# Three output stores under way in place of two, and every sixth store in three transfers

**Trace summary.** The page is one execution under the profiler, slowest core; times in us unless marked ns, Lnnn a source line. Parts: engine busy times, 40 slices in busy tenths (PEclk is TensorE's granted clock), DMA queues, the critical chain, the costliest instruction groups (busy, mean ns, idle before and its releaser), DMA issues.

```text
span 122.3 us, 1280 instructions; the slowest of 8 cores (120.8 to 122.7 us)
## 1 busy us (share of the span) xinstructions
PE 79.1 (65%) x440; PEld 40.5 (33%) x440; DVE 78.3 (64%) x156; ACT 10.7 (9%) x17; POOL 0.7 (1%) x6
## 2 busy tenths in 40 slices
PE   0002289799998989899899999999998850000000
PEld 0000045344444535445364463554554410000000
DVE  0000007779898898989999999999999991000000
ACT  4000010110110101011010010110110000000000
POOL 2000000000000000000000000000000000000000
PEclk9999999999999999999999999999999998555555
DMA  2999999999999988999999799999989999998994
GB/s 35 295 274 319 324 332 318 318 337 427 379 356 330 340 319 369 379 340 353 343 332 350 311 395 356 348 343 343 358 348 345 350 350 343 366 358 324 366 361 197
DMA packets 6261, 40.77 MB, mean 333 GB/s; under 512 B 624, under 2 KB 624, under 8 KB 6256
## 3 DMA queue, kind: packets, MB, share of 16 engines
q1 hardware_dynamic: 6256, 40.70, 93.9%
HBM read 8.19 MB, written 32.51 MB: 333 GB/s over the span
## 4 chain that ended last, share of the span: by engine, by line
DVE 33%; PE 29%; DMA 10%; issue 9%; SPq 1%; ACT 1%; DVEq 0%
DVE stage L256 26%; PE slot L207 23%; DMA x_sb<-x 10%; DVE stage L247 7%; PE turn_bank L191 6%; ACT xT L173 1%; SPq L129 1%; SPq L125 0%; DVEq L239 0%
## 5 line engine op out<-in xcount | busy, mean ns | idle before, releaser
L207 PE MATMUL slot<-w_raw,xT 64*128 64x448 f32 (+12 forms) x376 | 69.9, 489 | 7.1 <-DVE stage L256 4.0
L256 DVE TENSOR_TENSOR stage<-slot,x_sb 128x448 f32<-128x448 f32 (+12 forms) x124 | 52.9, 484 | 20.2 <-PE slot L207 19.6
L207 PEld LDWEIGHTS slot<-w_raw,xT 64*128 64x128 f32 x376 | 33.6, 190 | 37.0 <-issue 15.3
L247 DVE TENSOR_TENSOR stage<-slot,x_sb 128x960 f32<-128x960 f32 (+7 forms) x32 | 29.4, 919 | 2.8 <-PE slot L207 2.6
L191 PE MATMUL turn_bank<-ident,x_sb 128*128 128x128 f32 x64 | 11.2, 296 | 13.9 <-DMA x_sb<-x 13.9
L173 ACT COPY xT<-turn_bank 128x512 f32<-128x512 f32 x16 | 9.4, 586 | 80.5 <-PE turn_bank L191 80.5
L191 PEld LDWEIGHTS turn_bank<-ident,x_sb 128*128 128x128 f32 x64 | 6.9, 145 | 21.8 <-issue 16.8
L173 ACT ACT_TABLE_LOAD x1 | 1.3, 1283 | 0.7 <-PEq L304 0.7
L159 POOL TENSOR_SCALAR_AFFINE_SELECT ident<-ident 128x128 f32<-128x128 f32 x1 | 0.3, 294 | 0.2 <-POOL ident L157 0.2
L157 POOL MEMSET ident<- 128x128 f32 x1 | 0.2, 205 | 0.3 <-POOLq L304 0.3
L304 POOL MEMSET const-bfloat16-1.0<- 128x1 bf16 x1 | 0.1, 102 | 0.0
## 6 DMA issues: line engine op xcount, KB each, us to landing
out<-stage SPq DMA_DIRECT2D x32, 992.0 KB, 5.8
x_sb<-x SPq DMA_DIRECT2D x4, 1008.0 KB, 11.5
w_raw<-w SPq DMA_DIRECT2D x1, 2976.0 KB, 20.2
w_raw<-w SPq DMA_DIRECT2D x2, 496.0 KB, 6.9
```

The lines of the kernel that those rows point to most:

```text
L207: nc.tensor.matmul(slot[number % SLOTS][:, half * BANK:half * BANK + (q - p) * E], stacked[half * D:(half + 1) * D, g, s % 2, :], w_raw[ha ...
L247: done = nc.vector.tensor_tensor(bass.AP(out_a.tensor, out_a.offset, [out_a.ap[0], ((b - a) * E, 2), (E, n), (1, E)]), slot[number % SLOTS ...
L256: done = nc.vector.tensor_tensor(stage[:, s % STAGES, a * E:(a + q - p) * E].rearrange("b (p e) -> b p e", e=E), slot[number % SLOTS][:, h ...
```

**Timings so far.**

| what | before |
|---|---|
| time, median of 3 runs | 124.0 us (123.77 to 124.3) |
| the profiled execution's own time | 124.12 us |
| its span, slowest core (core 5) | 122.7 us |
| spans of the eight cores | 120.8 to 122.7 us |
| TensorE busy (the page, of a core with a span of 122.3 us) | 79.1 us (65%) |
| VectorE busy (the page) | 78.3 us (64%) |
| DMA moved | 40.77 MB, 333 GB/s mean: 8.19 MB read, 32.51 MB written |
| stores | 32 of 992.0 KB, 5.8 us each from issue to landing |

**Task.**

```python
# r_feature_emb: (2048, 32, 64) f32, bilinear_W: (496, 64, 64) f32
i_idx, j_idx = jnp.triu_indices(32, k=1)        # 496 pairs of fields
v_i = feature_emb[:, i_idx, :]
v_j = feature_emb[:, j_idx, :]
proj = jnp.einsum('bpd,pde->bpe', v_i, bilinear_W)
return proj * v_j                               # (2048, 496, 64) f32
```

**Modification.**

`IN_FLIGHT` goes from 2 to 3: SyncE waits for store s - 3 before it issues store s. Every sixth store (s = 5, 11, 17, 23, 29) is issued as three transfers: rows 0 to 111, rows 112 to 126, and row 127 in sixteen pieces of 496 bytes. Each of the three adds 16 to the semaphore of its stage buffer, so the waits for a landed store add up the transfers of all stores of that buffer so far.

```diff
--- before.py
+++ after.py
@@ -41,7 +41,10 @@
     TURN_BANKS = 2
     XT_PAIRS = 5
     STAGES = 16
-    IN_FLIGHT = 2
+    IN_FLIGHT = 3
+    QUEUES = 16
+    EVEN_ROWS = ROWS - QUEUES
+    EASED = 6
     FIRST_WS = 2
     W_COLS, CHUNK_COLS = w.shape[2], out.shape[2]
 
@@ -79,6 +82,14 @@
 
     UNITS = 3
 
+    def transfers(s):
+
+        return 3 if s % EASED == EASED - 1 else 1
+
+    def landed(s):
+
+        return 16 * sum(transfers(b) for b in range(s % STAGES, s + 1, STAGES))
+
     def halves_through(half, s, k):
 
         return sum(half == h for b in range(s + 1) for j in range(UNITS if b < s else k + 1)
@@ -144,13 +155,24 @@
                 if s >= IN_FLIGHT:
 
                     f = s - IN_FLIGHT
-                    sp.wait_ge(stored[f % STAGES], 16 * (f // STAGES + 1))
+                    sp.wait_ge(stored[f % STAGES], landed(f))
                 sp.wait_ge(unit_done, UNITS * (s + 1))
-                sp.dma_start(out_v[c, t, :, :], stage[:, s % STAGES, :]).then_inc(stored[s % STAGES], 16)
+                if transfers(s) == 1:
+                    sp.dma_start(out_v[c, t, :, :], stage[:, s % STAGES, :]).then_inc(stored[s % STAGES], 16)
+                else:
+
+                    last = ROWS - 1
+                    sp.dma_start(out_v[c, t, 0:EVEN_ROWS, :],
+                                 stage[0:EVEN_ROWS, s % STAGES, :]).then_inc(stored[s % STAGES], 16)
+                    sp.dma_start(out_v[c, t, EVEN_ROWS:last, :],
+                                 stage[EVEN_ROWS:last, s % STAGES, :]).then_inc(stored[s % STAGES], 16)
+                    sp.dma_start(out_v[c, t, last:ROWS, :].rearrange("b (q n) -> b q n", q=QUEUES),
+                                 stage[last:ROWS, s % STAGES, :].rearrange("b (q n) -> b q n", q=QUEUES)
+                                 ).then_inc(stored[s % STAGES], 16)
 
 
             for s in range(STEPS - IN_FLIGHT, STEPS):
-                sp.wait_ge(stored[s % STAGES], 16 * (s // STAGES + 1))
+                sp.wait_ge(stored[s % STAGES], landed(s))
 
         def gpsimd_program(pool):
 
@@ -231,7 +253,7 @@
                     dve.wait_ge(x_loaded[t], 16)
                 if s >= STAGES:
 
-                    dve.wait_ge(stored[s % STAGES], 16 * (s // STAGES))
+                    dve.wait_ge(stored[s % STAGES], landed(s - STAGES))
                 for k in range(UNITS):
                     number = UNITS * s + k
                     pieces = unit_of(c, k)
```

**Effect.** New time over old: 1.0105, so slower.

| | before | after |
|---|---|---|
| time, median | 124.12 us (6 runs, 123.77 to 125.09) | 125.44 us (6 runs, 125.25 to 125.78) |
| ratio after / before, 95% interval | | 1.0105 [1.0066, 1.0145] |
| stores, issue to landing | 5.8 us | 8.9 us (the 27 plain ones) |

The change made the kernel 1% slower. From the page after (core 6) and then from the page before (core 2, span 122.3 us): the DMA slices, the packets, and what was moved.

The account below looks back on a forecast made before the run. The prediction took the stores to bound the kernel, bytes divided by the 16 DMA engines' rate: 124.0 minus 1.2 (third store) minus 0.5 (easing) plus 0.4 (transfers) gives 122.7 us, range 121.2 to 124.4.

Parts of the forecast that it names:

- That the stores bound the kernel: Whole span: SyncE waits 78.1 us for stores to land, 15.9 us for VectorE; the last 20 us are stores alone.
- That filling the idle share is worth 1.2 us: From 40 to 98 us: a third store fills idle DMA engines, 1.6 us on core 5, 1.0 on core 7; 1.2 taken.
- The two microseconds at a share of 0.17: Core 5, 92 to 94 us, 64 and 71 GB/s: few engines finish both open stores; a third store would fill that.
- The uneven store, put at 0.5 us of gain: Five eased stores: helps if the engine of the last rows is slow; at most 1.7 us, 0.5 us taken.
- its ten more transfers, put at 0.4 us of cost: Extra transfers of the uneven stores: a tenth of a row's time each, an estimate, making 0.4 us of cost.
- The step behind the gain, that an engine loses 15/16 of a row: In each of 5 uneven stores the last rows' engine loses 15/16 of a row, 4.7 of its 256 rows.
- a tenth of a row's time for each transfer: Estimated cost of each of the ten extra transfers; a row takes 0.36 us, the ten together 0.4 us.
- The rival: Stores: shared memory sets the rate, three open only take longer each, extra transfers on top, 124.6 us; no separate chance given.

**Why the prediction was wrong.**

The forecast was a gain, 122.7 us with a range of 121.2 to 124.4, and a chance of 0.14 for slower by over 0.5%; the kernel took 125.44 us, 1.0105 [1.0066, 1.0145] times before. **The main cause is the third store under way.** With three open and every store one plain transfer the kernel took 125.44 us as well; with two open and the uneven stores it took 123.83 us. With three open the 16 engines of a core almost always have work, and in the even cores a few of them (two in core 6) get a smaller share of the rate. In core 6 they reach 3.8 us behind the median engine at store 27, and at the end they drain alone: the last engine of the even cores lands the last store (store 31) at 123.7 us on average, against 121.8 before, while the median engine is where it was (121.0 against 121.1). The limit of two had made the fast engines wait for them.

- **That the stores bound the kernel** was right. VectorE is busy 78 us in both and ends more than 20 us before the last store lands, and in the runs only the limit and the splitting of the stores were changed, and the time moved between 123.83 and 125.44 us.
- **That filling the idle share is worth 1.2 us** is the step that failed. The prediction took the 58 us from 40 to 98 us, in which core 5 and core 7 ran at 343 and 351 GB/s, and reckoned them up to the 353 and 357 GB/s of the following stretch, where the share is 1.00. The share filled: 0.95 to 1.01 on core 6, 0.92 to 1.01 on core 5. The store packets of 7,936 bytes grew by as much, from 344 to 364 ns on average over all cores between 40 and 98 us (worked out from the packet records of both traces), 6% more. Only core 5, the one with two microseconds at 64 and 71 GB/s, gained what was reckoned, from 343 to 352 GB/s; core 7 went from 351 to 354, core 6 from 350 to 349. Averaged over all engines of all cores, store 31 landed at 120.9 us instead of 121.2: 0.3 us, not 1.2. And the time isn't set by that average but by the last engine of the slowest core, which became 1.2 us later (123.9 against 122.7). For that end of the kernel the sum had no term.
- **The two microseconds at a share of 0.17** (core 5 before, 92 to 94 us) were read rightly and valued wrongly. A share of 0.17 is 2.7 of 16 engines, and a few engines were finishing both open stores while the others had nothing. But that wait was taken for waste, and in it the slow engines catch up: on core 5 before, the last engine was 3.3, 2.4 and 0.8 us behind the median one at stores 20, 21 and 22. When the limit of two was put back for the last eight stores alone, the gap of core 6 fell from 2.8 to 0.9 us within two stores, and the kernel took 124.44 us, 1.0042 [1.0014, 1.0069] times before and 1.0 us less than with three open throughout.
- **The uneven store, put at 0.5 us of gain, and its ten more transfers, put at 0.4 us of cost,** were only measured together. With two open they made 0.9982 [0.9956, 1.0007], which fits their difference of 0.1 us and also nothing at all; with three open the kernel took 125.44 us with them and without them, and the gap of the even cores was 2.7 us with them and 3.0 without. No run has one without the other. The step behind the gain, that an engine loses 15/16 of a row, isn't what ran: row 127 was to be spread over sixteen engines, and the packet sizes show it as one packet of 7,936 bytes. In the traces the transfers add 80 packets of 4 bytes at 9 ns, 0.05 us per engine, and about 7 us of issuing on SyncE's queue, spread over the kernel while other stores are open, where a tenth of a row's time for each transfer was reckoned.
- **The rival** that was named (shared memory sets the rate, three stores only take longer each, extra transfers on top, 124.6 us) had its first half right: from issue to landing a store takes 8.9 us instead of 5.8. Its second half, where it found the loss, was wrong: with three open and no extra transfers the whole loss is there. What it lacked is that the share of the rate isn't equal among the engines of one core.

The Trainium skill, "HBM Reference", section "Specifications (TRN2)", gives about 358 GB/s as a core's share when both cores of a pair stream. The 348 to 357 GB/s of all cores from 98 to 116 us, before and after, agree with it. On core 6 the share rose from 0.95 to 1.01 and the rate stayed at 350 and 349 GB/s: the engines weren't what was short. In the tail of the kernel after, where about two engines of core 6 are at work, a packet takes 300 ns (median of 11 after 121.3 us), against a median of 362 ns on that core between 40 and 98 us.

What stays open: which engines they are, and why mostly in the even cores. The trace doesn't name the engine of a packet. The Trainium skill, "DMA: Bandwidth & Descriptors", section "Latency and other measured facts", says that engines 7 and 15 are usually the slower ones in traces, with a cause that it calls a guess and that belongs to transfers issued from GpSimd, of which this kernel has none. No run here shows which of the 16 fall behind. That they are two in core 6 is read from the landings (at store 27 of the kernel after two are 3.5 and 3.9 us behind the median, the next one 1.6) and from the shares of 0.10 to 0.15; in core 4 it is one (3.3 us, the next 1.8). A kernel that gives them fewer rows wasn't tried.

**What to carry to other kernels.**

When stores are limited by a rate that cores share, a higher DMA share isn't a higher rate: before a gain is put on filling it, compare the GB/s of a stretch at share 1.0 with one below it on all cores (here 343 to 354 GB/s at shares of 0.92 to 0.97 before, and 349 to 354 at 1.01 after), not only on the one with the worst gap. Here the limit on open transfers was also what kept the 16 engines together; loosening it can lengthen the tail, so look at the share in the last microseconds (a share of 0.12 is two engines) and at the landing of the median and of the last engine. If more transfers are wanted in the middle, tighten the limit ahead of the end; here that brought back 1.0 of 1.4 us and didn't beat two throughout.

**What the runs showed of the hardware.**

- With two stores open (kernel before) the last engine of a core drifts to between 1.7 and 3.3 us behind the median one, depending on the core, and is back at 0.7 to 1.4 us at store 22; at store 31 it is 0.7 us behind in the even cores. With three or four open, the last engine of the even cores falls 3.1 to 4.1 us behind the median one (store 27), that of the odd cores 1.2 to 3.1 us. In all 14 runs of these kernels the slowest core is an even one; with two open and plain stores it was in 12 of 19. Between three and four open there is no difference (125.44 and 125.39 us).
- The drift isn't lasting: with three open and the limit put back to two for the last eight stores, it goes from 2.8 to 0.9 us (core 6).
- What the even cores leave, the odd ones take: in that kernel, from 98 to 116 us, the two cores of every pair of neighbours (0 and 1, 2 and 3, ...) together move 708 to 715 GB/s, split as 342 to 349 and 365 to 370, against 704 to 711 GB/s in the kernel before, split as 351 to 354 and 353 to 357.
- A store of 992 KB takes 5.8, 8.9 and 12.0 us from issue to landing with two, three and four open: 2.9, 3.0 and 3.0 us per store, the same rate.
- A contiguous row of 7,936 bytes written as sixteen pieces in the access pattern was issued as one packet, and its issue took 975 ns of SyncE's queue (median) against 332 ns for a plain store of 128 rows:

```profile
L161 SPq DMA_DIRECT2D out<-stage x27: 332/332/364, 20.9 to 116.2; - x27
L165 SPq DMA_DIRECT2D out<-stage x5: 332/333/346, 38.1 to 110.2; - x5
L167 SPq DMA_DIRECT2D out<-stage x5: 430/439/479, 38.5 to 110.6; - x5
L169 SPq DMA_DIRECT2D out<-stage x5: 233/975/997, 39.0 to 111.1; - x5
```
